# Pairwise embedding products with an MLP on one core: sums of eight steps, another order of the row steps, a third of the id comparisons on ScalarE, and an earlier dense split

## What was changed

- Sums are taken for eight steps at a time instead of four, and the products have 12 slots instead of 10.
- The chunks of pair sums lie without holes, so `w_sb` and `pij` have 5 chunks per half instead of 6, and the raw dense inputs lie in the buffer of the embeddings; the last couples' gathers of half 1 wait until they are read.
- The third looked-up couple's ids are compared on ScalarE as relu(1 - (id - row)^2), with 8 squares and 8 relus.
- The dense inputs are split behind step 15 instead of 58, and their two loads have a semaphore of their own.
- The order changes: which blocks go by rows (their numbers stay 12 and 16), where row steps are put between summed ones (`ROW_FROM`, `ROW_RATE`), and which engine sums which rows (VectorE 6 and 7 instead of 6 and 5, GpSimd 0 and 13 as before, ScalarE 18 and 12 instead of 18 and 14). Gathers are ordered 40 steps ahead instead of 30.

```diff
-LOOKUP_COLS = LOOKUP_BLOCKS + 2 * LOOKED_UP * HB
+LOOKUP_COLS = 2 * LOOKUP_BLOCKS + 2 * LOOKED_UP * HB
+
+LOOKUP_BY_ACT = LOOKED_UP - 1
...
-              ((4, 0), (6, 0), (7, 0), (8, 1), (9, 1), (10, 0), (11, 0), (11, 1), (12, 1), (12, 2), (13, 1), (13, 2),
-               (14, 0), (14, 2), (15, 0), (15, 1)))
-
-ROW_FROM = (5, 6)
-ROW_RATE = (1.75, 1.35)
+              ((4, 0), (8, 0), (9, 0), (9, 1), (10, 0), (10, 1), (11, 0), (12, 0), (12, 1), (12, 2), (13, 2), (14, 0),
+               (14, 1), (14, 2), (15, 0), (15, 2)))
+
+ROW_FROM = (10, 13)
+ROW_RATE = (0.8, 2.0)
...
-DVE_ROWS_AT = ((3, 5, 8, 12, 14, 15), (1, 3, 7, 13, 31))
-
-
-POOL_ROWS_AT = ((), (2, 4, 6, 11, 17, 18, 20, 21, 22, 23, 26, 28, 30))
-GATHER_LEAD = 30
-
-WARM_UPS = 5
+DVE_LAG = 4
+
+DVE_ROWS_AT = ((4, 5, 12, 14, 19, 21), (0, 2, 12, 13, 27, 28, 31))
+
+
+POOL_ROWS_AT = ((), (4, 5, 9, 11, 15, 16, 17, 18, 19, 22, 24, 25, 29))
+GATHER_LEAD = 40
+
+WARM_UPS = 8
 T_SLOTS = 3
-SUM_STEPS = 4
+SUM_STEPS = 8
 SUM_LAG = 3
 LAST_SUMS = 2
-PROD_SLOTS = 10
+PROD_SLOTS = 12
...
-DENSE_STEP = 58
-MLP_LOADS = 10
-MLP_AT = (1, 13, 22, 30, 50)
-NEAR = 6
+DENSE_STEP = 15
+MLP_LOADS = 8
+DENSE_LOADS = 2
+MLP_AT = (2, 15, 22, 27, 46)
+NEAR = 3
...
-                due(min(sums_at + [HALVES * N_STEPS - 1]), "reduce", h, i, 0)
+                due(min(sums_at + [base + i + DVE_LAG, HALVES * N_STEPS - 1]), "reduce", h, i, 0)
...
+                if h == HALVES - 1 and c == COUPLES - RAW_COUPLES:
+
+                    pool.wait_ge(dense_ready, 3)
...
+            act.wait_ge(lookup_in_loaded[0], 16)
+            act.wait_ge(lookup_in_loaded[LOOKUP_BY_ACT], 16)
+            for c in range(LOOKUP_BLOCKS + 1):
+                if c < LOOKUP_BLOCKS:
+                    nc.scalar.activation(onehot[c][LOOKUP_BY_ACT], lookup_sb[:, lookup_ids(LOOKUP_BY_ACT)], ACT.Square,
+                                         bias=minus_row[:, c:c + 1]).then_inc(squared, 1)
+                if c > 0:
+                    act.wait_ge(squared, c)
+                    nc.scalar.activation(onehot[c - 1][LOOKUP_BY_ACT], onehot[c - 1][LOOKUP_BY_ACT], ACT.Relu,
+                                         bias=1.0, scale=-1.0).then_inc(onehot_by_act, 1)
...
-                    act.wait_ge(mlp_loaded, 16 * MLP_LOADS)
+                    act.wait_ge(dense_loaded, 16 * DENSE_LOADS)
...
-            for m in range(LOOKED_UP):
+            for m in range(LOOKUP_BY_ACT):
```

More of the change, by code:

```diff
@@ L122 @@
 FILLS = [-(-len(summed) // FILL_STEPS) for summed in SUMMED]
-SUM_CHUNKS = 2 * max(FILLS)
 ROWS = [16 * len(blocks) for blocks in ROW_BLOCKS]
 ROW_CHUNKS = max(-(-rows // P) for rows in ROWS)
-W_CHUNKS = SUM_CHUNKS + ROW_CHUNKS
 def packed(h, f):
@@ L135, in sum_chunks, with sum_chunk_count @@
     return [(2 * f, P)] if packed(h, f) else [(2 * f, P), (2 * f + 1, P)]
+def sum_chunk_count(h):
+    return sum(len(sum_chunks(h, f)) for f in range(FILLS[h]))
 def row_chunks(h):
-    return [(SUM_CHUNKS + c, min(P, ROWS[h] - c * P)) for c in range(-(-ROWS[h] // P))]
+    return [(sum_chunk_count(h) + c, min(P, ROWS[h] - c * P)) for c in range(-(-ROWS[h] // P))]
 def early_chunks(h):
     return [c for f in range(FILLS[h] - 1) for c in sum_chunks(h, f)] + row_chunks(h)
+W_CHUNKS = max(sum_chunk_count(h) + len(row_chunks(h)) for h in range(HALVES))
 def row_place(h, i):
@@ L324, in slot_pairs @@
                 for half, f in enumerate(fields_of(m)):
-                    row = SUM_CHUNKS * P + 16 * row_place(h, i) + 8 * jj + 2 * x + half
+                    row = sum_chunk_count(h) * P + 16 * row_place(h, i) + 8 * jj + 2 * x + half
                     rows[row] = pair_index(f, FIELD_ORDER[2 * n + jj])
@@ L350, in build @@
         w1_sb = sb("w1_sb", [P, ZM, H1])
-        dense_raw = sb("dense_raw", [P, BATCH])
         dense_x = sb("dense_x", [P, BATCH], F32R)
-        w1d_raw = sb("w1d_raw", [P, H1])
         dense_w = sb("dense_w", [P, H1], F32R)
@@ L371, in build @@
         row_of = lookup_sb[:, 0:LOOKUP_BLOCKS].bitcast(F32)
+        minus_row = lookup_sb[:, LOOKUP_BLOCKS:2 * LOOKUP_BLOCKS].bitcast(F32)
         def lookup_ids(m):
-            return slice(LOOKUP_BLOCKS + 2 * m * HB, LOOKUP_BLOCKS + 2 * (m + 1) * HB)
+            return slice(2 * LOOKUP_BLOCKS + 2 * m * HB, 2 * LOOKUP_BLOCKS + 2 * (m + 1) * HB)
+        dense_raw = emb[:, BT - 1, FIELDS * D - BATCH - H1:FIELDS * D - H1]
+        w1d_raw = emb[:, BT - 1, FIELDS * D - H1:]
+        RAW_COUPLES = (BATCH + H1) // (2 * D)
         ps = ctx.enter_context(nc.psum_tensor("ps", [P, 8, BATCH], F32))
@@ L387, in build @@
         ids_loaded = sem("ids_loaded")
+        dense_loaded = sem("dense_loaded")
         mlp_loaded = sem("mlp_loaded")
@@ L393, in build @@
         onehot_ready = sem("onehot_ready")
+        squared = sem("squared")
+        onehot_by_act = sem("onehot_by_act")
         looked_up = sem("looked_up")
@@ L458, in _ @@
                 load_chunk(k)
-                if 0 <= k - MLP_LOAD_CHUNK < len(mlp_loads):
-                    sp.dma_start(*mlp_loads[k - MLP_LOAD_CHUNK]).then_inc(mlp_loaded, 16)
+                load = k - MLP_LOAD_CHUNK
+                if 0 <= load < DENSE_LOADS:
+                    sp.dma_start(*mlp_loads[load]).then_inc(dense_loaded, 16)
+                elif DENSE_LOADS <= load < len(mlp_loads):
+                    sp.dma_start(*mlp_loads[load]).then_inc(mlp_loaded, 16)
             sp.wait_ge(y_ready, HALVES)
@@ L666, in look_up @@
                     for c in range(LOOKUP_BLOCKS):
-                        pe.wait_ge(onehot_ready, m * LOOKUP_BLOCKS + c + 1)
+                        if m == LOOKUP_BY_ACT:
+                            pe.wait_ge(onehot_by_act, c + 1)
+                        else:
+                            pe.wait_ge(onehot_ready, m * LOOKUP_BLOCKS + c + 1)
                         for x in range(2):
@@ L840 @@
     arrays = {
-        "lookup_in": _np.concatenate([rows.view(_np.int32), _np.tile(lookup_ids, (P, 1))], axis=1),
+        "lookup_in": _np.concatenate([rows.view(_np.int32), (-rows).view(_np.int32), _np.tile(lookup_ids, (P, 1))],
+                                     axis=1),
         "lookup_tables": _np.stack([_np.concatenate([table_blocks(a[f"tbl_{f}"]) for f in fields_of(c)], axis=1)
```

## The computation

```python
e = jnp.stack([tbl_f[ids[:, f]] for f in range(32)], axis=1)        # 512 x 32 x 64
rows, cols = np.triu_indices(32, k=1)                               # 496 pairs
p, q = e[:, rows, :], e[:, cols, :]
pij = jnp.einsum('bpe,dpe,bpd->bp', p, kernel, q)                   # kernel 64 x 496 x 64
z = pij @ W.T + b                                                   # 256
h = jnp.concatenate([z, dense_ctx], axis=1)                         # 272
h = jnp.maximum(h @ W_top1 + b_top1, 0.0)                           # 512
h = jnp.maximum(h @ W_top2 + b_top2, 0.0)                           # 256
y = h @ W_top3
```

## Baseline

| | us |
|---|---|
| median of 3 runs | 231.83 (231.77 to 234.91) |
| profiled execution | 230.62 |
| its span in the profile | 228.8 |
| TensorE busy | 211.7 (93%) |
| VectorE busy | 173.7 (76%) |
| ScalarE busy | 143.8 (63%) |
| GpSimd busy | 156.9 (69%) |

### Its profile

One profiled execution on the slowest core, in us unless ns is written; L12 is line 12 of the kernel. 1 busy time (PEld: TensorE's weight loads), 2 busy tenths in 40 slices (PEclk: granted clock), 3 DMA queues, 4 the chain that ended last, 5 costly groups with the idle time before them and its releaser, 6 DMA issues.

```text
span 228.8 us, 4645 instructions
## 1 busy us (share of the span) xinstructions
PE 211.7 (93%) x1408; PEld 121.1 (53%) x1408; DVE 173.7 (76%) x173; ACT 143.8 (63%) x1070; POOL 156.9 (69%) x200
## 2 busy tenths in 40 slices
PE   4998777999999999879799999999999999998896
PEld 3676534645366354355566446556464664443583
DVE  3933828677999999996997891997997948989020
ACT  2011100019979599998949982959999773996221
POOL 5887777777777777777777778878801888885000
PEclk9999999999999999979999999999999999999999
DMA  6923415557874374414732530433442115000000
GB/s 189 396 70 102 134 23 169 160 170 237 322 227 112 114 204 124 123 23 120 202 93 67 123 109 11 122 100 105 121 168 92 33 66 186 3 3 0 0 0 0
DMA packets 11305, 26.45 MB, mean 116 GB/s; under 512 B 3153, under 2 KB 3793, under 8 KB 11282
## 3 DMA queue, kind: packets, MB, share of 16 engines
q1 hardware_dynamic: 7570, 22.36, 29.8%
q0 software_dynamic: 3712, 3.81, 7.9%
HBM read 26.16 MB, written 0.00 MB: 114 GB/s over the span
## 4 chain that ended last, share of the span: by engine, by line
PE 63%; POOL 12%; issue 9%; DVE 7%; ACT 4%; DMA 3%; POOLq 0%; DVEq 0%
PE ps L720 20%; PE ps L713 18%; POOL emb L479 11%; PE ps L742 11%; PE ps L751 4%; DVE row_prod L586 4%; ACT row_prod L531 3%; PE ps L797 3%; PE ps L807 3%; PE ps L685 3%; DVE prod L596 2%; DMA emb<-in_tbl,ids_sb 2%; POOL row_prod L496 1%; DMA ids_sb<-in_ids 1%; DVE row_sums L602 1%
## 5 line engine op out<-in xcount | busy, mean ns | idle before, releaser
L479 POOL DMA_INDIRECT emb<-in_tbl,ids_sb x116 | 114.2, 984 | 36.0 <-issue 34.1
L531 ACT ACTIVATE row_prod<-row_prod 128x64 f32<-128x64 f32 x512 | 122.5, 243 | 13.8 <-DVE row_prod L586 13.7
L596 DVE TENSOR_TENSOR prod<-ps,et 128x1024 f32<-128x1024 f32 x72 | 85.4, 1217 | 27.5 <-PE ps L720 27.4
L531 ACT ACTIVATION_READ_ACCUMULATOR row_prod<-row_prod 128x1 f32 x512 | 96.9, 189 | 0.0
L720 PE MATMUL ps<-et,kw 64*128 64x256 f32 x576 | 75.1, 393 | 5.7 <-DVE row_prod L586 2.1
L586 DVE TENSOR_TENSOR row_prod<-ps,emb 128x1024 f32<-128x1024 f32 x56 | 66.5, 1215 | 8.8 <-PE ps L713 8.8
L720 PEld LDWEIGHTS ps<-et,kw 64*128 64x128 f32 x576 | 55.7, 190 | 31.4 <-issue 27.9
L713 PE MATMUL ps<-kw,et 64*128 64x512 f32 x224 | 58.7, 615 | 0.0
L496 POOL TENSOR_TENSOR row_prod<-row_prod 128x512 f32<-128x512 f32 (+4 forms) x65 | 39.4, 607 | 16.5 <-DVE row_prod L586 12.4
L742 PE MATMUL ps<-prod,sel 128*32 128x512 f32 (+1 forms) x320 | 34.9, 556 | 0.0
L713 PEld LDWEIGHTS ps<-kw,et 64*128 64x128 f32 x224 | 19.6, 187 | 20.2 <-issue 19.5
(11 more groups left out here) (39 smaller groups left out, 67.8 us busy)
## 6 DMA issues: line engine op xcount, KB each, us to landing
kw<-in_k_chunks SPq DMA_DIRECT2D x32, 512.0 KB, 3.7
emb<-in_tbl,ids_sb POOLq DMA_INDIRECT x116, 2.7
emb<-in_lookup_tables SPq DMA_DIRECT2D x3, 512.0 KB, 5.4
w_sb<-in_w_t SPq DMA_DIRECT2D x2, 768.0 KB
w_sb<-in_w SPq DMA_DIRECT2D x2, 512.0 KB
pij<-in_lookup_in SPq DMA_DIRECT2D x2, 256.0 KB, 5.0
pij<-in_lookup_in SPq DMA_DIRECT2D x1, 260.0 KB, 2.8
w1d_raw<-in_w_dense SPq DMA_DIRECT2D x1, 256.0 KB
```

What stands on the lines that cost most here:

```text
L479: pool.indirect_dma_start(emb[:, bt, (2 * c + x) * D:(2 * c + x + 1) * D], None, tables[f], bass.IndirectOffsetOnAxis(ids_sb[:, f, bt:bt + ...
L531: last = nc.scalar.activation(pairs, pairs, ACT.Copy, accum_out=row_sums[:, h * HBT + STEPS[h][i][4], row:row + 1])
L596: nc.vector.tensor_tensor(prod[:, a % PROD_SLOTS, :, :].rearrange("p j (g b) -> p j g b", b=HB), t.rearrange("p j (g b) -> p j g b", b=HB) ...
```

## On the chip

New time over old: 1.0309, so slower.

The changed kernel takes 240.26 us (median of 4 runs, 238.65 to 240.59) against 232.18 us before (median of 4 runs, 231.77 to 234.91): a ratio of 1.0309, 95% interval 1.0216 to 1.0401. It is slower, outside the predicted range.

The account below looks back on a forecast made before the run. Gathers bound the kernel until 40.3 us, VectorE until about 115 us, TensorE in half 1. Sum: 231.8 - 2 - 1 - 1.4 + 0.8 = 228.2 us, range 224.5 to 232.5 us.

Parts of the forecast that it names:

- a gain in half 0: Half 0 after 40.3 us, where VectorE sets the end: about 2 us from dense subtractions, about 1 us from row steps.
- a gain from wider sums in half 1: Half 1, bound by TensorE: nine groups of sums become five, each saved worth about 0.35 us, so 1.4 us gained.
- a small loss from clustered row steps: Half 1, stretches without MLP work: two row steps per summed step make TensorE wait, about 0.8 us back.
- gathers set the pace to about 40 us: Opening, until 40.3 us: GpSimd's unbroken chain of gathers sets the pace, and the change moves nothing there.
- the earlier dense split: Half 0: taking the dense subtractions to step 15, where VectorE has gaps, saves about 2 us.
- spread row steps: Half 0: spreading the row steps to the end of the half saves about 1 us.
- wider sums save nothing while VectorE is the limit: Half 0, to about 115 us: wider sums gain nothing there, since VectorE sets the end.
- the tail stays: End of the kernel: the tail was forecast unchanged, with no term in the sum.
- The strongest way to the other side: End of half 1: clustered rows and seven reductions keep VectorE behind, holding the row sums' transposes; about 234 us.

## Review

### Why the prediction was wrong

The prediction was 228.2 us, with a gain in half 0, a gain from wider sums in half 1 and a small loss from clustered row steps. Measured were 240.26 us against 232.18 us, a ratio of 1.0309 (1.0216 to 1.0401).

**The main cause: one load of kernel weights came too late, which the prediction had no term for.** The step that failed is this: the prediction moved the row steps of half 1 and put what that does to the order of the loads at nothing, without a reason. The loads of the chunks go through one queue in order of chunk number, each held until eight steps ahead of its own first use. The new order of the row steps in half 1 moved the first use of chunk 22 from step 88 to step 91 and that of chunk 23 from step 92 to step 84. The queue stood at chunk 22 until step 83, and chunk 23 had one step to land. TensorE stood for 5.56 us at 145 us, and ran at a mean granted clock of 0.63 in the 7.3 us behind it, which cost 2.6 us more: 8.2 us. With the loads released ahead of the earliest use of any chunk still in the queue, and nothing else changed, the ratio to the kernel before fell from 1.0309 to 1.0023 (0.9978 to 1.0068). In the same comparison the changed kernel with its load as late as ever, and matmuls that nobody needs put into the wait, took 234.6 us against 228.24 us with the loads in time. The kernel before, with its chunk 23 released only as step 92 is due, rose from 228.49 to 234.89 us (one run), 3.70 us of it waiting and 3.0 us the lower clock.

The two profiled executions differ by 10.0 us. The changed kernel was 3.3 us ahead when half 0 was summed; then it lost 8.2 us by the late load, about 3 us in the rest of half 1, and 1.7 us by a lower clock in the last layers. The ratios put the late load at 2.9%, or 6.6 us, which is less than the 8.2 us of the trace; the difference is not explained.

The lower clock came from the idle time: with 5.42 us of other matmuls put into the wait it stayed at 1.00. The Trainium skill says in "TensorE: Matmul & The Clock Gate", under "HAM oscillation — how this bites in real kernels", that waits for DMA between bursts of matmuls send the clock back to its half rate; this case's traces agree, with steps and sums at 2.08 and 5.32 us behind the wait against 1.13 and 3.64 us.

**The opening: the equal times are luck.** The prediction said that gathers set the pace to about 40 us and that the change moves nothing there, and step 12 starts at 41.6 us in both profiled executions. But each holds a delay of its own. One of the first gathers took GpSimd 3.26 us to issue in the kernel before and 4.84 us in the changed one, and the changed kernel then waited 2.15 us for a gather and ran three steps in 4.53 us instead of 2.86 us at the lower clock. In traces without such a slow gather, step 12 came at 38.5 us with the change and its loads in time, where no gather was waited for after 30.5 us, and at 40.2 us in the kernel before with one load late, which waited 1.83 us for one. So the change may well gain between 1 and 2 us here that were not forecast, by one trace of each.

**Half 0: a gain as forecast, but its size is partly luck.** It forecast 3 us, 2 from the earlier dense split and 1 from spread row steps. From step 12 to step 68, where half 0 is summed, the changed kernel took 77.1 us against 80.4 us, 3.3 us less. Of these, 1.4 us are a lower clock that the kernel before had behind a wait of 2.14 us at 98 us (two steps in 3.66 instead of 2.27 us). In the run of that kernel with one load of half 1 late, which is the same up to there, the clock did not fall behind the same wait and the stretch took 79.2 us: 2.1 us of gain are left. How they divide was not run. That wider sums save nothing while VectorE is the limit held: with sums of four, step 68 came 2.7 us later where step 12 had come 2.9 us later.

**Wider sums in half 1: the size came out, the way to it only in part.** 1.4 us were forecast for four groups saved, 0.35 us for each. In the changed order of steps, sums of four instead of eight took 1.6 us more from step 68 to the last step. But the sums themselves took only 0.6 us more (a group of eight takes 3.64 us, two of four 1.92 us each); the rest was in the steps, which the forecast did not have.

**The rest of half 1: under-sized, and the reason given for it fell.** A loss of 0.8 us was forecast, from two row steps for each summed one, so half 1 and the tail should have been 0.6 us shorter in all. With the loads in time they took 225.5 - 115.6 = 109.9 us from step 68, against 228.8 - 122.0 = 106.8 us before: 3.1 us longer, 3.7 us off. But with half 1 arranged as before, at 1.35 row steps for each summed one, they took 111.2 us, and the ratio was 1.0038 (0.9994 to 1.0082). So the loss is there without the clustering. A candidate is the longer stretch of steps between groups of eight sums, in which steps start 1.13 us apart, at VectorE's pace, instead of 0.86 us. It can't be all: with sums of four in the changed order, the steps of half 1 from step 68 to the last took 91.3 us, against 89.7 us with sums of eight and 86.6 us before. What costs the 3 us stays open.

**The tail: as long as before where the clock stayed up, but another wait in it, misread afterwards.** The prediction said that the tail stays. From the start of the last step to the end it took 20.2 us before and 20.2 us with the loads in time. The wait ahead of the transposes of the row sums grew from 0.83 us to 1.78 us, but the last layer of half 0, 1.02 us, no longer stands there. In the changed kernel it took 21.9 us, since the first layer's first part took 3.65 us instead of 1.97 us, at a clock of 0.57; what tipped the clock in one and not in the other is open. These lines show it, before and changed:

```profile
211.47 0.63 PE L696 MATMUL ps<-ident,row_sums 128*128 128x128 f32 x4 [0.83 <-POOL row_sums L496]
212.94 1.97 PE L751 MATMUL ps<-pij,w_sb 128*128 128x256 f32 x8 [0.84 <-ACT pij L522]
...
219.76 0.63 PE L733 MATMUL ps<-ident,row_sums 128*128 128x128 f32 x4 [1.78 <-ACT row_prod L565]
221.23 3.65 PE L788 MATMUL ps<-pij,w_sb 128*128 128x256 f32 x8 [0.84 <-ACT pij L556]
```

The longer wait was put down to ScalarE, but moving ScalarE's last row sum to VectorE made the kernel 3.2 us slower (231.45 against 228.24 us): VectorE had been the later one by 0.5 us.

The strongest way to the other side that the prediction named, VectorE behind at the end of half 1, was the wrong one: only the longer wait in the tail resembles it, and it is a small part of the loss.

### What to carry to other kernels

Where loads go through one queue in a fixed order and each is held until "n steps ahead of its own first use", a reordering of the compute can turn an early load into a late one, with no new work anywhere. Before such a change is timed, list for every load its first use and the step at which the queue reaches it, given what stands ahead of it; the smallest distance is the one that counts. And price a wait of TensorE in the middle of the kernel at more than its length: here 5.56 us of waiting cost 8.2 us, and 3.70 us cost 6.7 us.

### What the runs showed of the hardware that was not expected

- The clock can fall in one execution and stay up in another behind the same wait. Behind a wait of 2.14 us for VectorE, in the same part of the same program, two steps took 3.66 us in one execution and 2.27 us in another. Behind 1.78 and 0.84 us ahead of the first layer, its first part took 3.65 us in the changed kernel's trace and 1.97 us in those with the loads in time or with the wait filled. Behind 2.40 and 0.84 us, and behind 2.90 and 0.84 us, it took 3.75 us, and the transposes between the two waits already took 1.08 and 1.09 us instead of 0.63 us.
- GpSimd took 0.94 to 0.95 us in the median to issue an indirect gather, in every trace where this was read, but one of the changed kernel's first took 4.84 us and one of the first in the kernel before 3.26 us. The gathers behind them follow in a chain with 0.3 us between, so the 24th, the last one that TensorE's transposes ahead of step 11 wait for, was issued at 35.9 and 35.3 us, and at 33.0 and 33.7 us in the two traces without a slow one (loads in time, and one load late). Step 12 came at 41.6 us in both of the former and at 38.5 and 40.2 us in the latter. The trace of sums of four has one of 3.26 us as well, and its step 12 at 41.5 us.
- A wait on several engines was put down to ScalarE, whose sum ended at 207.55 us, though VectorE's ended at 208.09 us, 0.1 us before TensorE went on.
